# A hybrid block on one core: the front of the scan written out by chunk, and expert items as a walk through experts and tiles

## What was changed

The front. `ident`, `W_in` and the norm's weights get a semaphore of their own (`ld_w`). The loops over pairs of chunks are written out, with x made ahead of z, the ReLU of dt moved from VectorE to ScalarE, and the Exp and Ln activations regrouped: Exp for chunks 0, 1 and then 2, 3, and all eight Ln at the end. GpSimd scales X before it works the rope products. The small tiles of the rope work move from `arena` to `U`.

```diff
-            with act.Fori(0, NCH // 2) as i:      # per pair: x_pad, z silu; x silu; BC copy; Exp x4; Ln x4
...
+            x_padded(0)
+            act.wait_ge(m1_xn, 2)
+            normed(2)
+            normed(3)
+            table(ACT.Silu)
...
+            z_silu(0)
+            x_padded(1)
+            z_silu(1)
+            x_padded(2)
+            x_silu(0)
+            z_silu(2)
+            z_silu(3)
+            x_padded(3)
+            x_silu(1)
+            dt_relu(0)
+            x_silu(2)
+            dt_relu(1)
+            x_silu(3)
+            dt_exp(0)
+            dt_exp(1)
+            dt_relu(2)
+            dt_relu(3)
+            dt_exp(2)
+            dt_exp(3)
+            for c in range(NCH):                  # Ln of every chunk, both halves
...
+            taps(0)                               # VectorE
+            taps(1)
+            dt_folded(0)
+            taps(2)
+            dt_folded(1)
+            taps(3)
+            bc_split(0)
+            bc_split(1)
+            dt_folded(2)
+            dt_folded(3)
+            bc_split(2)
+            bc_split(3)
...
+            x_in(0)                               # TensorE, after the weights' transposes
+            x_turned(2)
+            x_turned(3)
+            z_in(0)
+            x_in(1)
+            x_in(2)
+            z_in(1)
+            x_in(3)
+            z_in(2)
+            z_in(3)
+            dt_bc(0)
+            dt_bc(1)
+            b_turned(0)
+            b_turned(1)
+            dt_bc(2)
+            pe.wait_ge(ld_f, LOADED_F)
...
+            pe.wait_ge(st_rope, 12)
...
+            dt_bc(3)
+            b_turned(2)
+            last = b_turned(3)
```

```diff
+        def tile_of(e, n):
+            return bass.ds(e * P + (NQ - 1 - n) * P, P)
+        def expert(e, at, n):
+            return bass.ds(e * EW + at, n)
+        def expert_of(engine, n):
+            return engine.value_load(eb[0:1, n:n + 1], min_val=max(0, n - NQ + 1), max_val=min(n, NE - 1))
...
-                tile_at[n] = pe.value_load(tb[0:1, n:n + 1], min_val=0, max_val=NQ * P)
-                expert_at[n] = pe.value_load(eb[0:1, n:n + 1], min_val=0, max_val=(NE - 1) * EW)
...
-                                            xall[:, bass.ds(tile_at[n], P)], start=True, stop=True)
+                                            xall[:, tile_of(at_expert[n], n)], start=True, stop=True)
...
-                                            flat[:, bass.ds(expert_at[n] + (W1 + b * C), C)], start=(b == 0), stop=(b == NI - 1))
+                                            flat[:, expert(at_expert[n], W1 + b * C, C)], start=(b == 0), stop=(b == NI - 1))
...
+            shared1(2)
             for r in range(4):
                 slots(r)
-            shared1(2)
+            shared2(2)
...
-            addresses(0)
-            addresses(1)
+            at_expert[0] = expert_of(pe, 0)
             turn(0)
             turn(1)
             layer1(0)
-            pe.wait_ge(f["x"], 2 + k * RUN["x"])
+            at_expert[1] = expert_of(pe, 1)
+            pe.wait_ge(f["x"], 3 + k * RUN["x"])
             for n in range(NB):
...
                     layer1(n + 1)
+                if n + 2 < NB:
+                    at_expert[n + 2] = expert_of(pe, n + 2)
                 layer2(n)
-                if n + 2 < NB:
-                    addresses(n + 2)
...
-            shared2(2)
             shared2(3)
```

```diff
-            ln_root(a, ln_set("lnb", 1))
-            table(ACT.Exp)
...
             x_out(0)
+            ln_root(a, ln_set("lnb", 1))
+            table(ACT.Exp)
```

More of the change, by code:

```diff
@@ L546, in ffn_vector, with add_shared @@
                     last.then_inc(f["lo"], 1)
[L548 to L552, removed]
+            def add_shared(c):
+                v.wait_ge(f["l2"], c + 1 + k * RUN["l2"])
+                nc.vector.tensor_tensor(X[:, chunk(c), :], bank[4 + c % 2][:].rearrange("p (n c) -> p n c", c=C),
+                                        X[:, chunk(c), :], ALU.add).then_inc(f["x"], 1)
@@ new lines, in ffn_vector @@
+            add_shared(0)
+            add_shared(1)
+            nc.vector.tensor_copy(coef[:, 0, :], cnt[:]).then_inc(f["g"], 1)
+            nc.vector.tensor_copy(coef[:, 1, 0:NE - 1], cnt[:, 1:NE]).then_inc(f["g"], 1)
+            nc.vector.tensor_scalar(endb[:], ends[:, 1, :], 1.0 / P, (1.0 - P) / (2.0 * P), ALU.mult, ALU.add)\
+                .then_inc(f["g"], 1)
+            g[0] += 3
+            v.wait_ge(f["g"], g[0])
+            then(nc.vector.tensor_scalar(endb[:], endb[:], float(3 << 22), None, ALU.add))
@@ L554, in ffn_vector @@
+            then(nc.vector.tensor_scalar(endb[:], endb[:], float(3 << 22), NQ - 1.0, ALU.subtract, ALU.min))
+            then(nc.vector.tensor_tensor(endb[:], endb[:], iota[:, 1:NE + 1], ALU.add))
+            then(nc.vector.tensor_tensor(past[:], endb[:].unsqueeze(1).broadcast_to([P, NB, NE]), bcast(iota[:, 0:NB], NE),
+                                         ALU.is_le))
             v.wait_ge(f["ic"], (k + 1) * RUN["ic"])
             nc.vector.tensor_scalar(trow[:], bank[6][:, 0:NQ], -1.0, 0.0, ALU.add, ALU.max).then_inc(f["tr_i"], 1)
-            then(nc.vector.tensor_tensor(upto, upto, first, ALU.subtract))
@@ L558, in ffn_vector @@
[L558 to L568, removed]
+            nc.vector.tensor_reduce(ebf[:], past[:], AX_X, ALU.add).then_inc(f["g"], 1)
+            nc.vector.tensor_tensor(part3, past[:].unsqueeze(1).broadcast_to([P, 2, NB, NE]),
+                                    coef[:].unsqueeze(2).broadcast_to([P, 2, NB, NE]), ALU.mult).then_inc(f["g"], 1)
@@ L575, in ffn_vector @@
[L575 to L582, removed]
@@ L598, in result @@
                     v.wait_ge(f["by"], 2 * n + k * RUN["by"])
-                nc.vector.scalar_tensor_tensor(out=tile, in0=flat[:, bass.ds(cols_of[n] + (EW - C), C)], scalar=mine, in1=tile,
+                nc.vector.scalar_tensor_tensor(out=tile, in0=flat[:, expert(at_expert[n], EW - C, C)], scalar=mine, in1=tile,
                                                op0=ALU.mult, op1=ALU.add).then_inc(f["by"], 1)
@@ L740, in turn @@
                 nc.tensor.transpose(bank[n % 2][:, 0:P], xrow[:, n % UB, 0:C], ident[:]).then_inc(f["bt"], 1)
-            tile_at, expert_at = {}, {}
-            def addresses(n):
-                tile_at[n] = pe.value_load(tb[0:1, n:n + 1], min_val=0, max_val=NQ * P)
-                expert_at[n] = pe.value_load(eb[0:1, n:n + 1], min_val=0, max_val=(NE - 1) * EW)
+            at_expert = {}
             def layer1(n):
@@ L1258, in _ @@
                                   cmask_f.unsqueeze(1).broadcast_to([P, 512 // P, P])).then_inc(st_const, 1)
+            pool.wait_ge(in_r, 14)
+            pool.wait_ge(m1_st, NCH)
+            for n in range(NT):
+                last = nc.gpsimd.tensor_scalar(X[:, n, :], X[:, n, :], in_s[:, n:n + 1], in_b[:, n:n + 1], ALU.mult, ALU.add)
+            last.then_inc(m3_xu, 1)
             pool.wait_ge(ld_b, LOADED_B)
@@ L1277, in _ @@
                     pool.wait_ge(st_rope, n)
-            pool.wait_ge(in_r, 14)
-            pool.wait_ge(m1_st, NCH)
-            for n in range(NT):
-                last = nc.gpsimd.tensor_scalar(X[:, n, :], X[:, n, :], in_s[:, n:n + 1], in_b[:, n:n + 1], ALU.mult, ALU.add)
-            last.then_inc(m3_xu, 1)
             def step_size(c, h):
@@ L1343, in _, with x_padded @@
                     ln_rows(act, "ln0", c, m1_st)
+            act.wait_ge(st_zero, 3)
+            def x_padded(c):
+                if c >= 2:
+                    act.wait_ge(m1_cv, 2 * (c - 1))
+                for h in range(2):
+                    act.wait_ge(m1_xz, X_AT[c] + h + 1)
+                    nc.scalar.activation(xpad[:, c % 2, h, :, KC - 1:KC - 1 + S],
+                                         bank[2 * (c % 2) + h][:].rearrange("p (b t) -> p b t", b=BPC), ACT.Copy)\
+                        .then_inc(m1_xe, 1)
@@ new lines, in z_silu, with x_silu, normed @@
+            def z_silu(c):
+                for h in range(2):
+                    act.wait_ge(m1_xz, Z_AT[c] + h + 1)
+                    nc.scalar.activation(zs[:, h, cols(c)], bank[4 + h][:], ACT.Silu).then_inc(m1_ze, 1)
+            def x_silu(c):
+                for h in range(2):
+                    act.wait_ge(m1_cv, 2 * c + h + 1)
+                    nc.scalar.activation(xc[:, h, cols(c)], conv[:, c % 2, h, :], ACT.Silu).then_inc(m1_xc, 1)
+            def normed(c):
+                act.wait_ge(m1_tr, c + 1)
+                nc.scalar.activation(xT[:, cols(c)], bank[4 + c][:], ACT.Identity, bias=nb[:, 0:1],
+                                     scale=nw[:, 0:1]).then_inc(m1_xn, 1)
@@ new lines, in dt_relu, with dt_exp @@
+            def dt_relu(c):
+                s = c % 2
+                for h in range(2):
+                    act.wait_ge(m2_mm, 3 * c + h + 1)
+                    nc.scalar.activation(dtx[:, h, cols(c)], bank[2 * s + h][:], ACT.Relu, bias=bdt[:, h:h + 1])\
```

(158 more changed lines are left out.)

209 lines of the change are left out of this document (57 added, 152 removed).

## What the kernel has to compute

```python
def block(x):                                   # each layer sees a layer-normed x
    x = x + mamba(ln(x)); x = x + ffn(ln(x))
    x = x + attention(ln(x)); x = x + ffn(ln(x))

def mamba(x):                                   # inner width 256, state 16
    x_part, z = split(layernorm(x) @ W_in.T)
    xc = silu(causal_conv4(x_part))             # 4 taps
    dt = softplus(xc @ W_dt.T + b_dt); B = xc @ W_B.T; C = xc @ W_C.T
    h_t = h_{t-1} * exp(A * dt_t) + xc_t * B_t * dt_t      # 256 steps
    y = (sum_n h_t * C_t + xc * D) * silu(z)
    return x + y @ W_out.T

def ffn(x):                                     # 8 experts, 2 chosen, inner width 512
    logits = relu(x @ Wr1 + br1) @ Wr2 + br2
    out = silu(x @ Ws1 + bs1) @ Ws2 + bs2       # shared expert
    for e in range(8): out += w[:, e] * (silu(x @ We1[e] + be1[e]) @ We2[e] + be2[e])
```

## The kernel as it stood

| what | value |
|---|---|
| time, median of 3 | 804.64 us (802.97 to 804.88) |
| profiled execution: its time, its span | 803.6 us, 801.8 us |
| granted TensorE clock, mean | 0.941 of full |
| busy: PE, DVE, ACT, POOL | 676.2 (84%), 558.0 (70%), 486.0 (61%), 388.5 (48%) us |
| chain that ended last: PE, DVE, issue | 64%, 17%, 7% of the span |
| one indirect gather (L436), one indirect scatter (L442), on POOL | 1000 ns, 1021 ns |
| matmuls of an item: layer 1 (L754), layer 2 (L763), one of them | 293 ns, 276 ns |

### One profiled run, no edit

The page is one execution under the profiler, slowest core; times in us unless marked ns, Lnnn a source line. Parts: engine busy times, 40 slices in busy tenths (PEclk is TensorE's granted clock), DMA queues, the critical chain, the costliest instruction groups (busy, mean ns, idle before and its releaser), DMA issues.

```text
span 801.8 us, 15035 instructions
## 1 busy us (share of the span) xinstructions
PE 676.2 (84%) x4481; PEld 463.5 (58%) x4493; DVE 558.0 (70%) x1321; ACT 486.0 (61%) x1211; POOL 388.5 (48%) x384
## 2 busy tenths in 40 slices
PE   2797797998988968699999399999999868799993
PEld 2354443544444434488888276666666636588883
DVE  4775799997998974834544678777777738445445
ACT  5655887795996855166554256766666552466550
POOL 4913799686895861436763121122221010737740
PEclk9978799998999999899999589999999979999997
DMA  7700000000000020011112200000000020101105
GB/s 169 236 1 0 1 1 1 0 2 0 1 2 0 0 80 27 24 31 45 50 42 61 72 1 1 2 1 2 2 1 2 1 106 1 53 24 49 53 31 164
DMA packets 24854, 26.88 MB, mean 34 GB/s; under 512 B 5605, under 2 KB 17434, under 8 KB 24778
## 3 DMA queue, kind: packets, MB, share of 16 engines
q1 hardware_dynamic: 20458, 17.29, 7.0%
q0 software_dynamic: 4320, 8.64, 3.7%
HBM read 16.48 MB, written 9.44 MB: 32 GB/s over the span
## 4 chain that ended last, share of the span: by engine, by line
PE 64%; DVE 17%; issue 7%; SPq 4%; ACT 4%; POOL 3%; DMA 0%; ACTq 0%; DVEq 0%; POOLq 0%
PE banks L754 11%; PE banks L1763 10%; PE banks L763 8%; PE banks L1094 6%; SPq L1174 4%; PE banks L1127 3%; DVE conv L1583 3%; PE banks L1754 3%; PE banks L1108 2%; POOL conv L1309 2%; PE banks L1099 2%; PE banks L1707 2%; PE banks L740 2%; DVE X L657 2%; PE banks L690 2%
## 5 line engine op out<-in xcount | busy, mean ns | idle before, releaser
L1309 POOL TENSOR_TENSOR conv<-conv,bcr 128x512 f32<-128x512 f32 x128 | 160.2, 1277 | 51.2 <-DVE conv L1583 49.2
L1583 DVE TENSOR_TENSOR_SCAN conv<-decay,banks 128x512 f32<-128x512 f32 x128 | 149.1, 1201 | 12.1 <-PE banks L1763 7.8
L1763 PE MATMUL banks<-conv,ident 128*128 128x512 f32 x256 | 140.7, 632 | 15.6 <-POOL conv L1309 7.4
L857 ACT ACTIVATE arena<-banks,ngm 128x128 f32<-128x128 f32 (+1 forms) x256 | 86.6, 422 | 72.3 <-DVE ngm L925 72.3
L405 ACT ACTIVATE conv<-banks,arena 128x128 f32<-128x128 f32 x240 | 68.4, 368 | 49.6 <-PE banks L754 48.6
L442 POOL DMA_INDIRECT results<-arena,trow x64 | 65.3, 1021 | 61.0 <-DVE arena L603 48.8
L436 POOL DMA_INDIRECT arena<-rows_x,trow x64 | 64.0, 1000 | 60.5 <-DVE trow L555 41.6
L1408 ACT ACTIVATE decay<-arena,Am 128x510 f32<-128x510 f32 x128 | 84.7, 710 | 0.0
L763 PE MATMUL banks<-we,conv 128*128 x624 | 82.8, 276 | 0.9 <-ACT conv L405 0.9
L1024 POOL TENSOR_SCALAR arena<-arena,own 128x256 f32<-128x256 f32 x28 | 25.3, 921 | 116.6 <-ACT arena L883 116.6
L763 PEld LDWEIGHTS banks<-we,conv 128*128 128x128 f32 x624 | 76.0, 192 | 1.4 <-issue 1.2
(11 more groups left out here) (259 smaller groups left out, 1258.4 us busy)
## 6 DMA issues: line engine op xcount, KB each, us to landing
rows_x<-D SPq DMA_DIRECT2D x16, 256.0 KB, 2.4
arena<-results SPq DMA_DIRECT2D x8, 512.0 KB, 6.6
we<-in_L_ffn_We SPq DMA_DIRECT2D x1, 2048.0 KB
we<-in_L_ffn_We SPq DMA_DIRECT2D x8, 256.0 KB
X<-in_L_attn_a_x SPq DMA_DIRECT2D x4, 256.0 KB, 4.0
arena<-rows_x,trow POOLq DMA_INDIRECT x64, 2.6
results<-arena,trow POOLq DMA_INDIRECT x64
out<-X SPq DMA_DIRECT2D x4, 256.0 KB, 2.3
```

The lines of the kernel that those rows point to most:

```text
L857: last = nc.scalar.activation(PR[:, t % 2, j, at:at + kw], score_bank(t, j)[:, at:at + kw], ACT.Exp, bias=ngm[:, t % 2, h, qt, w:w + 1])
L1309: nc.gpsimd.tensor_tensor(hst[:, u, :], hst[:, u, :], Csb[:, i % 2, :], ALU.mult).then_inc(m3_hc, 1)
L1583: nc.vector.tensor_tensor_scan(hst[:, u, :], decay[:, u, :, :].rearrange("p b t -> p (b t)"), src[:], 0.0, ALU.mult, ALU.add).then_inc(m3_ ...
L1763: nc.tensor.matmul(bank[4 + h][:], ident[:], hst[:, u, :], start=(m == 0 and u < 2), stop=(m == NP - 1 and u >= 2)).then_inc(m3_ns, 1)
```

## Forecast, written ahead of the run

The prediction took the front, the TensorE-paced expert loop and the joint between first FFN and attention to set the end: 7 + 10 + 2 + 3 = 22 us, so 804.6 becomes 783 us, range 769 to 798.

## Measured

Faster: a run takes 3.6% less time than it did.

The changed kernel takes 775.46 us (median of four, 773.82 to 778.61) against 804.76 us: 29.3 us less, a ratio of 0.964 with a 95% interval of 0.9599 to 0.9681. Its profiled execution took 778.61 us with a span of 776.8, 25.0 us less than the span before.

The account below looks back on a forecast made before the run.

Parts of the forecast that it names:

- That TensorE's own sequencer, and no other engine, paced an item: Expert loop: an item takes 2.43 us though its matmuls need some 1.9, so the sequencer paces it.
- The size: 0.2 to 0.3 us an item, 5 us a loop, 10 in all: Expert loops: one load instead of two saves this for each of about 34 items; 5 us for each FFN.
- That GpSimd's pairs of scatter and gather catch up and cap the loop: Expert loop: a GpSimd pair of about 2.65 us catches up and caps the gain, taken as 5 us for each FFN.
- That the start of the loop stays: Head of the expert loop: no gain, as addresses come sooner but slots and row indices come later.
- The front: 7 us: Before the scan: taps start about 5.5 us sooner, two table loads go; against it, VectorE's ReLU waits and late Ln.
- The two joints behind the FFNs: 1 us each: VectorE's last shared addition waits 2.81 us for TensorE; one block moves before the loop, results' DMA allows about 1 us, twice.
- The start of attention: 3 us: Attention's first copy, at 451.42 us, no longer stands behind the second chunk's root and table load: 3 us.
- The strongest way to the other side: Expert loops: multiplying out addresses costs TensorE's sequencer 0.4 us an item net, 27 us over two loops; about 812 us.

## Review

### Why the prediction was right, and which of its terms were mis-sized

The main cause of the gain is the load that TensorE no longer makes for each expert item (one in place of two): the two expert loops gave 17.8 of the 25.0 us by which the profiled executions differ. With a second, unused load put back on TensorE alone, the kernel took 794.5 us instead of 775.5, an item went from 1.90 to 2.35 us (medians), and the two loops from 81.8 and 80.0 to 89.4 and 88.9 us; before the change they took 89.7 and 90.0. So 16.5 of the 17.8 us that the loops gained hang on that one load. VectorE lost a load per item too, and that is not what counted: with a second, unused load put back on VectorE alone the kernel took 779.9 us and the loops 82.4 and 82.0.

Point by point:

- **That TensorE's own sequencer, and no other engine, paced an item, and that one load in place of two would show there.** Right. The gap stands in front of the matmuls with nothing but issue ahead of it. The Trainium skill, "Perfetto Trace Analysis", section "Sequencer Loop", says that a sequencer pushes engine instructions into a queue, while it begins control instructions itself, in its microcode. The trace agrees in this: in the changed kernel a load begins at 368.20 us on the sequencer while layer 2's matmuls run, the last of which starts at 368.44. With two loads between layer 1 and layer 2, TensorE stood still for 0.15 to 0.41 us there, and with one load not at all.
- **The size: 0.2 to 0.3 us an item, 5 us a loop, 10 in all.** This is the term that failed. An item fell from a median of 2.33 us (2.43 in the item that the forecast had read) to 1.90, all the way to its matmuls' own time (0.89 + 0.89 + 0.11), and the loops gave 7.9 and 9.9 us. The estimate had taken half of a gap of 0.5 us for half of the loads. The sequencer's own rows, first the kernel before and last the changed kernel (line, operation, count: shortest/median/longest ns, first and last start in us), show why it does not work like that:

```profile
L745 PEldq TENSOR_LOAD <-tb x78: 295/303/497, 334.9 to 776.8; - x78
L745 PEldq FUSED_REGOPS  x78: 146/151/165, 335.4 to 777.1; - x78
L745 PEldq SEQ_ASSERT  x78: 18/18/28, 335.6 to 777.4; - x78
L746 PEldq TENSOR_LOAD <-eb x78: 294/302/422, 335.7 to 777.4; - x78
...
L367 PEldq TENSOR_LOAD <-eb x78: 296/301/495, 327.8 to 750.6; - x78
```

  Each value costs a load and two instructions behind it, and from the load's start to the sequencer's next instruction the median is 0.65 us in both kernels. The matmuls that are already queued hide that as long as the sequencer's work for an item is shorter than the item's matmuls. With two loads the sequencer took 2.33 us an item and the matmuls 1.90, so the sequencer set the pace. With one it would be about 1.7 (an estimate, 2.33 - 0.65), and the matmuls set it. The items that carry a block of the shared expert bear this out: with their longer matmuls they took 2.76 us each in both kernels, whether an item had two loads or one. So one load costs nothing here, and the second all that it adds above 1.90 us. With the one load moved behind layer 2 the kernel took 777.0 us and an item 2.01, so the place matters little. Over some 34 items a loop 0.43 us would have been 14.6 us (an estimate); the next point is what took the rest.
- **That GpSimd's pairs of scatter and gather catch up and cap the loop.** Right. From 380 to 400 us TensorE waits for gathered rows again and again. The chain of waits of the changed kernel there (start us, us, what):

```profile
380.85 1.02 POOL results L455
...
382.17 2.53 DMA arena<-rows_x,trow
...
385.07 1.04 PE banks L753 x8
```

  TensorE's layer 1 at 385.07 follows a scatter (1.02 us) and 2.53 us from the gather's start to its rows. Moving each gather ahead of one scatter gave 769.2 us, 6.2 less, and loops of 77.8 and 77.3 us. The gather's own row shows only 0.97 us of the 2.53. The Trainium skill, "Perfetto Trace Analysis", section "DMA Instruction — SWDGE (GPSIMD)", says that the profiler ends such an instruction when its descriptors are made, not when its data have moved; this trace agrees, with those two numbers.
- **That the start of the loop stays.** Missed, by 2.2 and 2.1 us to the good. The row indices do come later in the stage, as forecast: 31.9 us behind the statistics instead of 30.6. But the 3.86 us of issue ahead of the first transposed tile, with four loads in it, are gone, and the tile starts 35.8 us behind the statistics instead of 39.1. No run took this head of the loop back alone.
- **The front: 7 us.** Right for the first scan (6.9 us), somewhat high for the whole: with the front alone changed the kernel took 798.7 us, 5.9 less. The scan stretch behind it took 221.1 us instead of 218.6 (219.3 to 221.2 in all kernels with the new front). GpSimd's step-size products, named in the prediction, ended at 75.6 us, as late as the first two scans, and the mean granted clock of the stretch was 0.93 instead of 0.95. The two were not told apart. Among the kernels with the new front, whose products all end there, the stretch took 221.1 to 221.2 us at 0.93 and 219.3 to 220.4 at 0.94, so most of the 2.4 us goes along with the clock.
- **The two joints behind the FFNs: 1 us each.** Too high: 0.4 and 0.2 us. Behind a shorter wait for TensorE's shared block (2.18 us in the first FFN, 2.81 before) VectorE now waits 2.68 and 3.24 us for the results' DMA.
- **The start of attention: 3 us.** Right in size (3.8 us), but the prediction had no term for what came behind: attention took 199.5 us instead of 194.7 in the profiled execution, and with that gave it all back there. The attention stretches of the kernels, one profiled execution of each, sort by the granted clock and by nothing else that was changed:

| kernel | order of work at attention's start | mean granted clock in attention | attention, us |
|---|---|---|---|
| before | old | 0.96 | 194.7 |
| front alone changed | old | 0.96 | 194.9 |
| changed kernel | new | 0.93 | 199.5 |
| second load on TensorE | new | 0.94 | 197.7 |
| second load on VectorE | new | 0.94 | 197.7 |
| the load behind layer 2 | new | 0.94 | 197.9 |
| products between FFN and attention | new | 0.96 | 194.7 |
| gathers one place earlier | new | 0.96 | 194.8 |

  The windows of the changed kernel at attention's start, and then its whole attention (stretch, length, busy times, granted clock):

```profile
448.00:453.00 5.00, 5.00 (x24) 3.63 (x22) 3.41 (x9) 2.11 (x6) 0.00 (x0) 0.50 0.00 0
453.00:458.00 5.00, 5.00 (x35) 3.44 (x35) 2.21 (x5) 1.90 (x7) 0.00 (x0) 0.50 0.00 0
458.00:463.00 5.00, 5.00 (x46) 3.47 (x44) 3.98 (x11) 2.63 (x9) 2.28 (x3) 0.87 0.00 2
...
433.18:632.71 199.53, 184.00 (x1726) 129.91 (x1726) 143.69 (x363) 118.82 (x341) 35.35 (x47) 0.93 0.01 1
```

  And the same two of the kernel whose gathers come one place earlier, with the same order of work:

```profile
438.00:443.00 5.00, 5.00 (x26) 3.24 (x26) 2.20 (x5) 2.71 (x8) 0.00 (x0) 0.50 0.00 0
443.00:448.00 5.00, 5.00 (x47) 3.90 (x47) 4.29 (x10) 2.63 (x8) 0.00 (x0) 0.81 0.01 3
448.00:453.00 5.00, 4.75 (x43) 3.41 (x45) 4.19 (x12) 3.21 (x10) 0.97 (x2) 1.00 0.00 0
...
428.35:623.15 194.80, 178.98 (x1726) 126.73 (x1726) 143.53 (x364) 118.81 (x341) 35.35 (x47) 0.96 0.01 2
```

  Half clock (1.2 GHz) lasts until about 459 us in the one, 26 us behind its first q and k products, and until about 445 in the other, 17 us behind. (In the kernel with its load behind layer 2 it came back after 17 us too, but was at half again from 498 to 505 us.) Why it came back later in one than in the other stays open: both had left TensorE idle for 9 us before, and filling that idle stretch with products that nobody reads did not speed up the whole (774.3 us). Nor is the long attention shown to belong to the changed kernel: its four executions took 773.8 and 774.2 us at a mean clock of 0.937, and 776.7 and 778.6 at 0.928 and 0.927, and only the last, slowest one was profiled.
- **The strongest way to the other side: addresses multiplied out at every use cost TensorE 0.4 us an item.** It did not come about. The sequencer's rows hold five address instructions an item in both kernels, one ahead of layer 1 and four ahead of layer 2, 46 ns long before and 51 to 60 ns after (medians), so the product rides in instructions that were there anyway; what went is one load and the two instructions behind it. The 812 us given for this way do not come out of its terms either: 804.6 plus 27, less the 12 us of front, joints and attention, is about 820.

The whole, 775.5 us, lies 7.5 us below the forecast of 783. By the profiled executions the loops gave 8 us more than their term and their starts 4 more; the front (4.4 us left behind the scan) and the joints gave 4 less, and attention and the end took 6 back. That makes 25 us; the median of the changed kernel lies 3 us below its profiled execution.

### What to carry to other kernels

Where a loop takes addresses from values loaded at run time, read each engine's row for idle time with only issue ahead of it, and count the loads per item: here the second one on TensorE cost about 0.4 us an item and the first nothing, so halving the loads took the whole gap and not half of it. An item takes the longer of the sequencer's work (0.65 us a load here, and what else it issues) and the queued matmuls, so compare these two before sizing a gain. Then look for the next pacer before summing up, and work out where it starts to bind: VectorE's own second load stood at 2.10 us an item, and GpSimd's pair of scatter and gather at 2.6 us, and moving each gather ahead of one scatter was worth another 6.2 us.

### What the runs showed of the hardware that was not expected

- A value loaded into a register takes TensorE's sequencer 0.30 us for the load and 0.65 us until its next instruction. One load between layer 1 and layer 2 left no gap on TensorE; two left 0.15 to 0.41 us. On VectorE each load left a gap of about 0.4 us between two of its instructions.
- Attention, with the same instructions in the same order, took 194.8 us in one kernel and 199.5 in another, at mean granted clocks of 0.96 and 0.93; the clock stayed at half for 17 or for 26 us behind the first products, though TensorE had been idle for about 9 us ahead of both.
- The front, unchanged between them, had its first scan at 73.4 us in one profiled execution and at 77.1 in another. In the two kernels with the late scan (77.1 and 77.0 us) the clock was at half for 10 us between 21 and 56 us; in the other five with the new front (73.1 to 74.1 us) for at most 3.4 us there.
